# W1's first sixteen tiles loaded as two row halves from two DMA queues, in a recommender kernel with pairwise interactions

## What was changed

Each of W1's first sixteen tiles is loaded in two row halves: SyncE's queue takes partitions 0 to 63, ScalarE's takes 64 to 127. The semaphore of a tile therefore reaches 32 instead of 16, and later uses of it wait for one load more. ScalarE issues its W1 halves between the casts of the first seven steps, and the x parts that it loads move to other steps (ACT_PART gives half and part by step). On SyncE's side x's second part goes behind W1 tile 3 instead of tile 2, and Wc behind tile 12 instead of tile 8. The warm-up has 20 instead of 22 matmuls.

```diff
-WARM_UP = 22
+WARM_UP = 20
-X_PART1_AT = 3
+X_PART1_AT = 4
 X_PART2_AT = 8
-WC_AT = 8
+WC_AT = 12
-X_HALF1_AT = 6
+ACT_W1 = {0: (3,), 1: (4, 5, 6), 2: (7,), 3: (8, 9), 4: (10, 11), 5: (12, 13), 6: (14, 15)}
+ACT_PART = {0: (0, 1), 2: (0, 2), 7: (1, 0), 9: (1, 1), 11: (1, 2)}
...
+        def load_w1_rows(eng, k, side):
+
+            eng.dma_start(w_stage(0, k)[P // 2 * side:P // 2 * (side + 1), :],
+                          w1_rows(0, k)[NF // 2 * side:NF // 2 * (side + 1)]).then_inc(w_loaded[k], 16)
...
-            load_w1(0, 0)
+            load_w1_rows(sp, 0, 0)
             load_part(sp, 0, 0, (0, 1))
             for k in range(1, X_PART1_AT):
-                load_w1(0, k)
+                load_w1_rows(sp, k, 0)
...
         def _(act):
+            load_w1_rows(act, 0, 1)
             load_part(act, 0, 0, (2, 3))
 
             act.wait_ge(pool_set, 1)
             act.copy(warm[:, :], ones[:, 0:1])
+            for k in (1, 2):
+                load_w1_rows(act, k, 1)
 
             def hi_of_w1(w, k):
-                act.wait_ge(w_loaded[k], 16 * (w + 1))
+                act.wait_ge(w_loaded[k], 16 * (w + 2))
...
             for k in range(KT):
                 hi_of_w1(0, k)
-                if k in (0, 2):
-                    load_part(act, 0, 1 + k // 2, (2, 3))
-                if X_HALF1_AT <= k < X_HALF1_AT + len(PARTS):
-                    load_part(act, 1, k - X_HALF1_AT, (2, 3))
+                for kw in ACT_W1.get(k, ()):
+                    load_w1_rows(act, kw, 1)
+                if k in ACT_PART:
+                    load_part(act, *ACT_PART[k], (2, 3))
                 hi_of_x(0, k, True, slice(0, HB), first=True)
```

More of the change, by code:

```diff
@@ L357, in lo_of_w1 @@
             def lo_of_w1(w, k):
-                pool.wait_ge(w_loaded[k], 16 * (w + 1))
+                pool.wait_ge(w_loaded[k], 16 * (w + 2))
                 pool.wait_ge(w_hi, w * KT + k + 1)
@@ L763, in first_half @@
                     if k + 1 < KT:
-                        dve.wait_ge(w_loaded[k + 1], 16)
+                        dve.wait_ge(w_loaded[k + 1], 32)
                         dve.wait_ge(w_hi, k + 2)
```

## The computation

```python
# x: (2048, 32, 64); W1: (2048, 1024); W2: (1024, 512); W3: (512, 64); Wc: (64 + 496, 1)
gram = einsum('bnd,bmd->bnm', x, x);  pairs = gram[:, IU, JU]          # 496 pairs i < j
h = batchnorm(relu(x.reshape(2048, 2048) @ W1 + b1), g1, beta1)        # statistics over the batch
h = batchnorm(relu(h @ W2 + b2), g2, beta2)
y = concatenate([h @ W3 + b3, pairs], axis=1) @ Wc + bc                # (2048, 1), all float32
```

## Baseline

| what | value |
|---|---|
| median of 3 runs | 487.36 us (486.99 to 487.67) |
| the profiled execution's own time | 487.89 us, its span 486.2 us |
| TensorE busy | 480.1 us, 99% of the span |
| VectorE, ScalarE, GpSimd busy | 342.5, 167.5, 159.9 us |
| chain that ended last | TensorE 93%, DMA 2%, SyncE's DMA issues 2%, VectorE 2%, ScalarE 1% |
| DMA | 49.06 MB, 65% of it from SyncE's queue (31.94 MB) |

### Its profile

The page is one execution under the profiler, slowest core; times in us unless marked ns, Lnnn a source line. Parts: engine busy times, 40 slices in busy tenths (PEclk is TensorE's granted clock), DMA queues, the critical chain, the costliest instruction groups (busy, mean ns, idle before and its releaser), DMA issues.

```text
span 486.2 us, 7369 instructions
## 1 busy us (share of the span) xinstructions
PE 480.1 (99%) x2360; PEld 405.8 (83%) x2360; DVE 342.5 (70%) x592; ACT 167.5 (34%) x291; POOL 159.9 (33%) x154
## 2 busy tenths in 40 slices
PE   9999999999999999999999999999999999999996
PEld 9899988888888888888888888888888888888885
DVE  2787799799768985799889625833785484542576
ACT  4652733242113222353324223322433373342321
POOL 4583699964443344677970000000000000000000
PEclk9999999999999999999999999999999999999999
DMA  8999737600690049523920391087022000000000
GB/s 216 331 265 279 215 84 187 180 0 2 140 207 0 0 110 275 158 84 102 272 40 1 81 232 35 0 178 167 0 61 112 16 1 1 0 0 0 1 1 2
DMA packets 31636, 49.06 MB, mean 101 GB/s; under 512 B 2764, under 2 KB 11128, under 8 KB 31608
## 3 DMA queue, kind: packets, MB, share of 16 engines
q1 hardware_dynamic: 20368, 31.94, 25.9%
q10 hardware_dynamic: 11240, 16.78, 14.5%
HBM read 48.70 MB, written 0.01 MB: 100 GB/s over the span
## 4 chain that ended last, share of the span: by engine, by line
PE 93%; DMA 2%; SPq 2%; DVE 2%; ACT 1%; issue 0%; DVEq 0%; ACTq 0%
PE ps L547 29%; PE ps L548 29%; PE ps L549 29%; PE ps L573 3%; PE ps L574 3%; DMA h<-in_L_rec_W_dram 2%; SPq L271 1%; SPq L248 1%; DVE sum_in L958 0%; PE ps L625 0%; DVE st L900 0%; ACT x_raw L533 0%; DVE w_hl L768 0%; PE ps L659 0%; ACT w_hl L408 0%
## 5 line engine op out<-in xcount | busy, mean ns | idle before, releaser
L547 PE MATMUL ps<-x_hl,w_hl 128*128 128x512 f32 (+1 forms) x576 | 211.1, 366 | 1.3 <-POOL x_hl L380 1.2
L548 PE MATMUL ps<-x_hl,w_hl 128*128 128x512 f32 (+1 forms) x576 | 210.5, 365 | 0.0
L549 PE MATMUL ps<-x_hl,w_hl 128*128 128x512 f32 (+1 forms) x576 | 210.4, 365 | 0.0
L547 PEld LDWEIGHTS ps<-x_hl,w_hl 128*128 128x128 f32 x576 | 108.6, 189 | 19.5 <-issue 1.8
L549 PEld LDWEIGHTS ps<-x_hl,w_hl 128*128 128x128 f32 x576 | 108.6, 189 | 17.5
L548 PEld LDWEIGHTS ps<-x_hl,w_hl 128*128 128x128 f32 x576 | 108.6, 189 | 17.3
L414 ACT CAST x_hl<-xT 128x512 fp32r<-128x512 f32 (+1 forms) x96 | 55.9, 585 | 149.4 <-PE ps L549 76.8
L731 DVE TENSOR_TENSOR x_hl<-xT,x_hl 128x512 fp32r<-128x512 f32 (+1 forms) x89 | 63.2, 711 | 47.0 <-ACT x_hl L414 45.2
L369 POOL TENSOR_TENSOR xT<-xT,x_hl 128x512 f32<-128x512 f32 x32 | 43.5, 1358 | 36.1 <-DVE x_hl L731 36.1
L363 POOL TENSOR_TENSOR w_hl<-h,w_hl 128x512 fp32r<-128x512 f32 x33 | 50.0, 1520 | 15.2 <-ACT w_hl L408 14.5
L414 ACT CAST x_hl<-h 128x512 fp32r<-128x512 f32 (+1 forms) x48 | 26.4, 550 | 81.8 <-PE ps L574 73.2
(11 more groups left out here) (106 smaller groups left out, 376.6 us busy)
## 6 DMA issues: line engine op xcount, KB each, us to landing
h<-in_L_rec_W_dram SPq DMA_DIRECT2D x48, 256.0 KB, 6.6
x_raw<-in_r_x_dram SPq DMA_DIRECT2D x12, 1024.0 KB, 10.1
x_raw<-in_r_x_dram ACTq DMA_DIRECT2D x12, 1024.0 KB, 16.2
x_raw<-in_r_x_dram SPq DMA_DIRECT2D x8, 256.0 KB, 9.1
x_raw<-in_r_x_dram ACTq DMA_DIRECT2D x8, 256.0 KB, 10.4
x_raw<-in_L_rec_W_dram SPq DMA_DIRECT2D x1, 2048.0 KB, 9.1
x_raw<-in_r_x_dram ACTq DMA_DIRECT2D x8, 128.0 KB, 8.0
x_raw<-in_r_x_dram SPq DMA_DIRECT2D x8, 128.0 KB, 9.0
```

The source lines that it names most:

```text
L547: pe.matmul(acc, w_hi_ap, x_hi_ap, start=start, stop=False)
L548: pe.matmul(acc, w_hi_ap, x_lo_ap, start=False, stop=False)
L549: return pe.matmul(acc, w_lo_ap, x_hi_ap, start=False, stop=stop)
```

## On the chip

Change in run time: +1.0%.

The changed kernel takes 493.07 us (median of 4 runs, 492.51 to 493.48), the kernel before 487.51 us beside it. The ratio is 1.0105, 95% interval 1.0074 to 1.0136: slower by 5.6 us where 2.0 us less was forecast (485.3 us), and outside the stated range of 484.4 to 487.2.

A forecast was written before the change was run, and what follows sets the result against it. TensorE was taken to pace the kernel after the first 30 us, the only stretch changed. Gains of 0.35, 1.13 and 1.46 less 0.9 sum to 2.0 us: 487.36 - 2.0 = 485.3 us, range 484.4 to 487.2.

The forecast's parts named there:

- What bounds the kernel: Whole kernel: the change acts only in the first 30 us; what follows is paced by TensorE and shifts with it.
- the three gains: Start of the kernel: 0.35 us from the warm-up, 1.13 from the first wait, 1.46 from the second.
- the two waits: TensorE's waits at 13.44 and 24.70 us for x and a W1 tile, put at 1.13 and 1.46 us.
- Warm-up, a gain of 0.35 us: Before the first real matmul: four fp32 passes fewer, 0.66 us, of which about 0.35 us lies on the path.
- The wait at tile 3, a gain of 1.13 us: TensorE's wait at 13.44 us: W1 tile 3 ahead of x's second part saves 1.13 us.
- Tile 10 lands before it is needed, a gain of 1.46 us: TensorE's wait at 24.70 us: W1 on both queues, ahead of most of x's second half and Wc, saves 1.46 us.
- ScalarE's issues, a loss of 0.9 us: Steps 1 and 2: three issues each may delay x's high part about 1 us, 0.9 of it reaching TensorE.
- The rival at 489.4 us: Issues block ScalarE to step 6, half tiles land later, TensorE loses 2 us more than before; slower had chance 0.08.

## Afterwards

### Why the prediction was wrong

I forecast 485.3 us, 2.0 less than before: 0.35 from a shorter warm-up, 1.13 and 1.46 from W1 tiles that would land in time for steps 3 and 10, less 0.9 for more DMA issues between ScalarE's casts. The kernel took 493.07 us, 5.6 more.

**The main cause.** The half of each W1 tile that went to ScalarE's queue landed late, and a tile is usable only when both halves are there. That the split is to blame is shown by the kernel with all of the change but the split: 486.68 us, no slower than before. Tile 8 was cast at 24.88 us instead of 18.64, and TensorE's step 8, the ninth of sixteen, started at 26.98 instead of 20.95. In the changed kernel and in six of the seven variants that were run, step 8 started 2.09 to 2.10 us after that cast, and what was left of the span from there was nearly the same (us):

| kernel (profiled execution) | tile 8 cast | step 8 | span | rest |
|---|---|---|---|---|
| before | 18.64 | 20.95 | 486.2 | 465.2 |
| changed | 24.88 | 26.98 | 491.3 | 464.3 |
| changed, issues earlier | 21.61 | 23.70 | 489.4 | 465.7 |
| changed, even and odd partitions | 24.50 | 26.60 | 491.0 | 464.4 |
| changed, filler matmuls | 26.67 | 28.76 | 494.6 | 465.8 |
| changed, x first | 21.87 | 23.96 | 488.9 | 464.9 |
| changed, issues earlier and x first | 21.57 | 23.66 | 488.0 | 464.3 |
| all but the split | 18.41 | 20.50 | 484.9 | 464.4 |
| whole tiles, odd ones on ScalarE's queue | 18.54 | 21.97 | 486.6 | 464.6 |

In the last row it was x's third part, turned at 20.13, that held step 8, and that is the second half of the main cause. In the changed kernel that part was turned at 24.03 us, 5.89 later than before, because its share on ScalarE's queue stood behind the halves of tiles 4 to 7. By the last row step 8 follows x by 1.84 us, so with tile 8 alone in time it would have started at about 25.9 instead of 26.98 (an estimate from these two rows). What was late was all that ScalarE's queue carried.

In the kernel before, tile 8 was early enough for step 8 hardly to hang on it. Step 8 lost 6.0 us, and the wait at step 10 that the kernel before still had ahead of it, about 1 us, was gone: 26.98 - 20.95 = 6.0, less 465.2 - 464.3 = 0.9, is the 5.1 us between the spans.

**Where the 6.24 us of tile 8 come from.** Its late half was issued at 12.20 us, 2.7 later than the whole tile before (9.49), and was in flight until 24.88, 12.7 us where the whole tile took 9.2, which is 3.5 more. The first part is order in an instruction stream: ScalarE stood at its first cast of x from 6.02 to 8.49 us with the issues of the next halves behind it. Moving them ahead of that cast, and changing nothing in the queues' order, brought tile 8 to 21.61 and the kernel from 493.07 to 489.71 us. The second part goes with a lower DMA rate at engines just as busy: 241 GB/s from 8 to 20 us against 311. With the issues moved ahead it was 257, with x first as well 275, with whole tiles on alternate queues 289, with all W1 on one queue 305. Part of it was lost where one queue moved alone. From 12 to 13 us ScalarE's queue took 2.9% of the engines' time in the changed kernel, though its halves of tiles 4 to 7 had been issued by 11 us (why they did not move is open), and SyncE's half tiles came at 206 GB/s, where its whole tiles alone had come at 381. Halves of even and of odd partitions came at 271 in such a stretch, but helped little over the whole (251 GB/s, 492.03 us). From 13.5 to 14.5 us both queues moved and the changed kernel's rate was lower still, 148 GB/s, which stays open. How the rest of the rate loss divides between the halving and the use of the second queue was not settled: whole tiles on alternate queues still took 491.1 us at the median, from 488.2 to 495.1, with the kernel before at 486.85.

**Point by point.**

- *What bounds the kernel.* I held that TensorE paces it and that only the first 30 us change. Right: from step 10 to the end it took 461.5 us before and 461.4 after. With all of the change but the split it took 486.68 against 487.68 us. The 1.0 us less has the sign of the forecast gains, but the ratio of 0.999 (interval 0.997 to 1.0009) holds no change too, and it is a third of the 2.9 us that the three gains were to bring. In the trace of that kernel the first step is 0.11 us earlier and the waits at steps 3 and 10 are gone, but one of 0.9 us has come ahead of step 8.
- *The size of the two waits.* I took a step of twelve matmuls as 1.40 us, from 94 matmuls counted in 11 us. That count holds those that the edges of the stretch cut. The timeline of the kernel before has a step every 1.44 us (31.96, 33.40, 34.84), so the two waits were worth about 0.9 and 1.1 us, not 1.13 and 1.46.
- *Warm-up, a gain of 0.35 us.* Wrong. With the split left out the first step started only 0.11 us earlier, since x came later there too. In the changed kernel the warm-up ended at 8.23 us but the first step started at 9.45, because ScalarE's half of tile 0 stood ahead of x's quarters in its queue and x landed at 8.01. With these two exchanged the first step started at 8.38 and the kernel took 491.17 us. I had read the diff's new line ahead of x's load and given it no cost.
- *The wait at tile 3, a gain of 1.13 us.* Tile 3 was now ahead of x's second part. It no longer made TensorE wait, but tile 4 did, for 2.82 us, so the gain turned into a loss.
- *Tile 10 lands before it is needed, a gain of 1.46 us.* This is the step that failed. Tile 10 did hold up nothing, but only because tile 8, 6.24 us later than before, held up step 8 by 6.0 us. I argued from bytes: half of each tile, on two queues, ahead of x's second half. But a queue holds only what has been issued, and I did not lay ScalarE's issues on its own timeline, which in the trace of the kernel before already showed waits between its casts.
- *ScalarE's issues, a loss of 0.9 us.* Priced only in one direction, as issues that hold up casts. That direction was about right: steps 1 and 2 began 0.8 and 0.3 us behind the pace, each with ScalarE's cast of x behind its issues. The other direction, casts that hold up issues, was worth over 3 us. Both exist: with the issues ahead of the cast and x early, the cast itself waited until 9.39 for the issues, and the two mends together (490.14 us) gave no more than the earlier issues alone (489.71).
- *The rival at 489.4 us.* My strongest way to end slower named half tiles that land later than whole ones; that mechanism was right, its 2 us and the 0.08 that I gave to slower were far too small.
- *The clock.* I had not thought of it. Behind the wait of 2.82 us TensorE ran at 1.2 GHz from 19.9 to 23.3 us. It cost little there, since step 8 had to wait for its tile anyway: with filler matmuls ahead of step 4 the clock stayed full through that stretch, step 8 waited all the same, and the half clock fell behind the next wait, with the kernel at 495.87 us. The supply was slower in that kernel too, so it does not price the clock by itself.

### What to carry to other kernels

A load issued by a compute engine enters its queue only when that engine's program gets there: before moving loads to such an engine, write down for each issue which wait stands ahead of it, and what the issue holds up behind it. A tile split over two queues is as late as its later half, so the split can pay only if both halves are issued at the same time and the second queue brings bandwidth that the first lacks; here the 16 DMA engines were already busy throughout (a share of 1.08 from 8 to 20 us). And what stands behind the late loads in the same queue, here x, is late with them. Where supply limits the start, one engine free of other work that issues all of W1 in the order of need was the best of the forms tried.

### What the runs showed of the hardware

- Leading W1 over a second queue added no bandwidth. With all W1 on SyncE's queue the DMA engines' mean busy share from 8 to 20 us was 1.10 at 305 GB/s; with W1 over both queues it was 1.11 to 1.12 at 225 to 289 GB/s. The Trainium skill, "DMA: Bandwidth & Descriptors", section "Issuing engines are not separate DMA queues", says that transfers of all issuing engines run on the same 16 DMA engines, and that issuing from several saves only the time to initiate; the runs agree, and here the rate even came out lower.
- A queue that moved half tiles to partitions 0 to 63 with the other queue all but still came at 206 GB/s (changed kernel, 12 to 13 us, 2 KB rows), one with whole tiles of the same rows at 381 (kernel before, 12 to 13 us). With both queues moving one-sided loads, from opposite sides, it was 292 GB/s (changed kernel, 16.5 to 18 us).
- TensorE's granted clock fell to half for one stretch of 3.4 us (19.9 to 23.3 us) after an idle time of 2.82 us as the trace models it, in all four runs of the changed kernel by their mean clock of 0.996. It fell in the same way, for as long, behind an idle time of 2.78 us with the issues moved earlier (10.8 to 14.2 us) and behind one of 1.90 us with the filler matmuls (29.8 to 33.2 us), but not behind 2.09 us with whole tiles on alternate queues. With the even and odd halves two runs had a mean clock of 1.000 and took 491.3 us, two had 0.995 and 0.996 and took 492.8. That the clock made these 1.5 us is not shown: only a run with the half clock was traced, and in it step 8 stood 2.10 us behind its tile as elsewhere.
- Issuing a W1 half takes ScalarE 0.54 to 0.7 us in the changed kernel. A whole tile takes SyncE about 0.6 us in the kernel before, and ScalarE 0.54 to 0.7 us in the kernel with whole tiles on alternate queues. Between these two sizes the price was by the issue and not by its bytes.
